# Four graph layers: edge codes turned between Q's products, constants moved between engines, half of the third layer's Q moved into its attention

### What does this kernel compute?

```
L0: bias = -1e9, 0 on the diagonal; bias[dst, src] = edge_weight   (the last of equal edges counts)
    q, k, v = split(x @ Wqkv.T + b);  attention with 8 heads of 64 over scores + bias;  two layernorms, a 512x512 product
L1: x @ wc + mean over edges of (x @ wn) + bias
L2: scores[n, h, m] = q.k / 8, -1e9 where no edge;  softmax over the HEADS h;  out[n, h] = sum_m attn * v[m, h]
    h1 = layernorm(x + out @ Wo + b);  layernorm(h1 + relu(h1 @ W1 + b1) @ W2 + b2)
L3: concat(x, mean of neighbours) @ W.T + b
```

### What does the change do?

- GpSimd makes identity, pads, two iota columns, iota_2, the 16-bit identity, ones and eps in one run, without the wait for the edge casts. The zeroing of A_SD and W_SD and the diagonal move behind the ten distances.
- ScalarE writes the four constant columns, and the right code from the bits; VectorE writes the left code only.
- TensorE's front: Q's k = 0; then round 0, blocks 0 and 1 of k = 1, round 1, blocks 2 and 3 of k = 1, and so with k = 2, the spread of bases standing ahead of round 3; then k = 3. VectorE takes rounds 1 and 2 later among its small steps and round 3 behind the base subtraction.
- Third layer: Q's weights go to WA's second part (free since the first layer's attention). QT2 makes the first 256 queries only. The others are made in units 0 to 3 behind `others_out` (`later_queries`, one block a unit, in banks 2 and 3), and ScalarE evicts them behind the unit's exponential; TensorE waits for all four ahead of unit 4's scores.

The declarations of the new semaphores are left out; eight leading blanks are cut.

```diff
@@ -181,7 +181,8 @@
...
 probs = G[:, :].rearrange("p (k n) -> p k n", n=N)
-wqk2 = G[:, 0:4096].rearrange("p (w k n) -> p w k n", w=2, k=NB)
+wk2 = G[:, 0:2048].rearrange("p (k n) -> p k n", k=NB)
+wq2 = WA[:, 1, :, :]
 wcn = G[:, 8192:12288].rearrange("p (w k n) -> p w k n", w=2, k=NB)
@@ -399,8 +405,8 @@
...
     sp.dma_start(wcn[:, 0, :, :], blocks(a["wc"])).then_inc(loads["wcn"], 16)
-    for k, w in enumerate(("wq2", "wk2")):
-        sp.dma_start(wqk2[:, k, :, :], blocks(a[w])).then_inc(loads["wqk2"], 16)
+    sp.dma_start(wq2, blocks(a["wq2"])).then_inc(loads["wqk2"], 16)
+    sp.dma_start(wk2, blocks(a["wk2"])).then_inc(loads["wqk2"], 16)
     wait_full(sp, ("WO", NB - 1))
@@ -432,36 +438,27 @@
...
                        pattern=[[-1, P]], channel_multiplier=1).then_inc(consts, 1)
...
-    pool.wait_ge(edges_float, 2)
+    def pairs(code):
+        return code.rearrange("p t k -> p (t k)").bitcast(FP32).rearrange("p (t k) -> p t k", k=16)
+    pool.memset(pairs(code_l)[:, :, 9:16], 0.0).then_inc(pads_cleared, 1)
+    pool.memset(pairs(code_r)[:, :, 9:16], 0.0).then_inc(pads_cleared, 1)
+    pool.wait_ge(pads_cleared, 2)
+    def column(code, k):
+        return code[:, :, k].rearrange("p (g j i) -> p g j i", j=2, i=4)
+    pool.iota(column(code_l, CODE + 1), pattern=[[0, NT // 8], [-P, 2], [0, 4]], base=0, channel_multiplier=-1,
+              allow_small_or_imprecise_dtypes=True).then_inc(code_column, 1)
+    pool.iota(column(code_r, CODE), pattern=[[0, NT // 8], [P, 2], [0, 4]], base=0, channel_multiplier=1,
+              allow_small_or_imprecise_dtypes=True).then_inc(code_column, 1)
+    pool.iota(iota_2[:, :, :], pattern=[[1, P], [0, 2]], base=0, channel_multiplier=0,
+              allow_small_or_imprecise_dtypes=True).then_inc(consts, 1)
+    pool.wait_ge(consts, 1)
+    pool.tensor_copy(ident_16[:, :], ident[:, :]).then_inc(consts, 1)
     pool.memset(ones_row[:, :], 1.0).then_inc(consts, 1)
     pool.memset(eps[:, :], EPS).then_inc(consts, 1)
-    pool.wait_ge(consts, 1)
-    pool.tensor_copy(ident_16[:, :], ident[:, :]).then_inc(consts, 1)
-    pool.memset(code_l[:, :, CODE], 1.0).then_inc(consts, 1)
...
-    pool.wait_ge(code_ready, 2)
-    pool.memset(A_SD[:, :, :], 0.0).then_inc(zeroed, 1)
...
@@ -475,6 +472,12 @@
...
                                [P, GI, P, 2]), ALU.subtract).then_inc(key_distance, 1)
+    pool.memset(A_SD[:, :, :], 0.0).then_inc(zeroed, 1)
+    link(pool.memset(W_SD[:, :, :], NEG))
+    for b in range(NB):
+        pool.affine_select(out=W_SD[:, b, :], in_=W_SD[:, b, :], compare_op=ALU.not_equal, fill=0.0,
+                           base=b * P, pattern=[[-1, N]], channel_multiplier=1).then_inc(diag_set, 1)
+    pool.iota(window_i[:, :], pattern=[[WIN, NWIN]], base=0, channel_multiplier=0).then_inc(zeroed, 1)
     pool.wait_ge(base_ready, 1)
@@ -550,6 +553,14 @@
...
 def _(act):
+    act.wait_ge(consts, 1)
+    act.wait_ge(pads_cleared, 2)
+    for code, k, value in ((code_l, CODE, 1.0), (code_l, CODE + 2, 1.0), (code_r, CODE + 1, 1.0),
+                           (code_r, CODE + 2, -CODE * BIT * BIT)):
+        act.activation(code[:, :, k], ident[:, :], ACT.Copy, bias=value, scale=0.0).then_inc(code_column, 1)
+    act.wait_ge(bits_ready, 1)
+    act.activation(code_r[:, :, 0:CODE], bits_i[:, :, 0:CODE], ACT.Copy, bias=-BIT,
+                   scale=2.0 * BIT).then_inc(code_ready, 1)
     act.wait_ge(loads["col"], 16)
@@ -691,7 +702,7 @@
...
     for b in range(NB):
-        evac(("QT2", b), QB[:, b, :], bias=q0s[:, 1, b:b + 1], scale=SCALE)
+        evac(("QT2", b), QB[:, b, 0:UN], bias=q0s[:, 1, b:b + 1], scale=SCALE, src=lambda t: t[:, 0:UN])
@@ -724,6 +735,10 @@
...
         exp2(u)
+        if u < NB:
+            act.wait_ge(query_full, u + 1)
+            act.activation(QB[:, u, UN:N], bank[2 + u % 2][:, 0:UN], ACT.Identity, bias=q0s[:, 1, u:u + 1],
+                           scale=SCALE).then_inc(query_taken, 1)
         if u:
@@ -783,17 +798,16 @@
...
                                  ALU.bitwise_and)
-    link(last)
+    last.then_inc(bits_ready, 1)
+    dve.wait_ge(bits_ready, 1)
     dve.tensor_scalar(code_l[:, :, 0:CODE], bits_i[:, :, 0:CODE], 2.0 * BIT, -BIT, ALU.mult,
-                      ALU.add).then_inc(code_ready, 1)
-    dve.tensor_scalar(code_r[:, :, 0:CODE], bits_i[:, :, 0:CODE], 2.0 * BIT, -BIT, ALU.mult,
                       ALU.add).then_inc(code_ready, 1)
...
     link(dve.tensor_copy(lo_key, lo_i))
-    dve.wait_ge(consts, 11)
+    dve.wait_ge(consts, 5)
@@ -824,11 +838,10 @@
...
     link(dve.tensor_copy(packed_i[:, :], quarter[:, :, GI - 1]))
-    take_codes(1)
     for q in reversed(range(GI - 1)):
...
         link(dve.tensor_tensor(packed_i[:, :], packed_i[:, :], quarter[:, :, q], ALU.bitwise_or))
-    take_codes(2)
+    take_codes(1)
     link(dve.tensor_scalar(base_i[:, :], base_i[:, :], 2, None, ALU.logical_shift_left))
@@ -836,13 +849,14 @@
...
                       ALU.is_gt).then_inc(base_ready, 1)
-    take_codes(3)
+    take_codes(2)
     dve.wait_ge(base_spread, 1)
...
     link(dve.tensor_tensor(column_key, dst_rel, hiT, ALU.add))
+    take_codes(3)
@@ -1229,35 +1243,45 @@
...
-    def turn_codes():
...
+    def turn_codes(r):
+        for i, (code, taken) in enumerate(((code_l, rows_l_ready), (code_r, rows_r_ready))):
+            if r:
+                pe.wait_ge(taken, r)
+            by_tile = code.rearrange("p (t i) k -> p t (i k)", i=4)
+            for t in range(8):
+                last = nc.tensor.transpose(turned_codes[i][:, t * P:(t + 1) * P], by_tile[:, r * 8 + t, :],
+                                           ident_16[:, :])
+            last.then_inc(codes_turned, 1)
+    def query_part(k, b):
+        t = claim(("QT", b))
+        last = nc.tensor.matmul(t[:, :], cols(WA[:, 0, :, :], k, b), XT[:, k, :], start=(k == 0),
+                                stop=(k == NB - 1))
+        if k == NB - 1:
+            last.then_inc(ring_full, 1)
     for k in range(NB):
-        if k == NB - 1:
-            turn_codes()
         pe.wait_ge(loads[f"xT_{k}"], 16)
         pe.wait_ge(loads[f"wq0_{k}"], 16)
-        for b in range(NB):
-            t = claim(("QT", b))
-            last = nc.tensor.matmul(t[:, :], cols(WA[:, 0, :, :], k, b), XT[:, k, :], start=(k == 0),
-                                    stop=(k == NB - 1))
-            if k == NB - 1:
-                last.then_inc(ring_full, 1)
-    pe.wait_ge(base_ready, 1)
-    nc.tensor.matmul(bank[3][:, 2 * P:2 * P + NG], ones_row[:, :], base_row[:, 0:NG], start=True,
-                     stop=True).then_inc(base_spread, 1)
+        if k == 1:
+            pe.wait_ge(consts, 3)
+            pe.wait_ge(code_column, 6)
+            pe.wait_ge(code_ready, 2)
+        if k in (0, NB - 1):
+            for b in range(NB):
+                query_part(k, b)
+        else:
+            for half in range(2):
+                r = (k - 1) * 2 + half
+                if r == 3:
+                    pe.wait_ge(consts, 4)
+                    pe.wait_ge(base_ready, 1)
+                    nc.tensor.matmul(bank[3][:, 2 * P:2 * P + NG], ones_row[:, :], base_row[:, 0:NG],
+                                     start=True, stop=True).then_inc(base_spread, 1)
+                turn_codes(r)
+                for b in range(2 * half, 2 * half + 2):
+                    query_part(k, b)
     pe.wait_ge(loads["wk0"], 16)
@@ -1420,9 +1444,21 @@
...
     for b in range(NB):
-        product(("KT2", b), lambda k: cols(wqk2[:, 1, :, :], k, b), lambda k: XT[:, k, :])
-    for b in range(NB):
-        product(("QT2", b), lambda k: cols(wqk2[:, 0, :, :], k, b), lambda k: XT[:, k, :])
+        product(("KT2", b), lambda k: cols(wk2, k, b), lambda k: XT[:, k, :])
+    for b in range(NB):
+        t = claim(("QT2", b))
+        for k in range(NB):
+            last = nc.tensor.matmul(t[:, 0:UN], cols(wq2, k, b), XT[:, k, 0:UN], start=(k == 0),
+                                    stop=(k == NB - 1))
+        last.then_inc(ring_full, 1)
+    def later_queries(b):
+        if b >= 2:
+            pe.wait_ge(query_taken, b - 1)
+        for k in range(NB):
+            last = nc.tensor.matmul(bank[2 + b % 2][:, 0:UN], cols(wq2, k, b), XT[:, k, UN:N], start=(k == 0),
+                                    stop=(k == NB - 1))
+        last.then_inc(query_full, 1)
@@ -1480,8 +1516,12 @@
...
     for u in range(NU):
+        if u == NB:
+            pe.wait_ge(query_taken, NB)
         scores(u)
         others_out(u)
+        if u < NB:
+            later_queries(u)
         if u == NU - 1:
...
             side_product(0)
```

More of the change, by code:

```diff
@@ L304, in gnn_program @@
         consts = sem("consts")
+        pads_cleared = sem("pads_cleared")
+        code_column = sem("code_column")
+        bits_ready = sem("bits_ready")
         zeroed = sem("zeroed")
@@ L332, in gnn_program @@
         soft_exp = sem("soft_exp")
+        query_full = sem("query_full")
+        query_taken = sem("query_taken")
         side_full = sem("side_full")
```

(23 more changed lines are left out.)

### What did one profiled run look like?

One profiled execution on the slowest core, in us unless ns is written; L12 is line 12 of the kernel. 1 busy time (PEld: TensorE's weight loads), 2 busy tenths in 40 slices (PEclk: granted clock), 3 DMA queues, 4 the chain that ended last, 5 costly groups with the idle time before them and its releaser, 6 DMA issues.

```text
span 519.9 us, 6791 instructions
## 1 busy us (share of the span) xinstructions
PE 463.9 (89%) x2153; PEld 274.4 (53%) x2153; DVE 323.7 (62%) x653; ACT 181.5 (35%) x352; POOL 151.0 (29%) x161
## 2 busy tenths in 40 slices
PE   6769999999689999998999999757898799998995
PEld 2422256665558998443444444545553587443442
DVE  7978989899968774787125200489998700267115
ACT  1259677665448762112101021242343232002010
POOL 5449034433350024132003500246633400003000
PEclk9988999999887999998999999899999999999998
DMA  7700000000044008152400020000002100000002
GB/s 256 264 2 0 1 1 2 2 1 2 2 149 177 1 2 314 57 196 82 141 0 0 5 77 0 0 1 0 1 1 90 73 1 0 1 0 0 0 1 81
DMA packets 13601, 25.80 MB, mean 50 GB/s; under 512 B 896, under 2 KB 1280, under 8 KB 13568
## 3 DMA queue, kind: packets, MB, share of 16 engines
q1 hardware_dynamic: 13568, 25.38, 14.1%
HBM read 24.33 MB, written 1.05 MB: 49 GB/s over the span
## 4 chain that ended last, share of the span: by engine, by line
PE 58%; DVE 32%; issue 4%; ACT 3%; DVEq 2%; DMA 0%; POOL 0%; POOLq 0%; SPq 0%; ACTq 0%
PE ring L1207 32%; PE banks L1376 5%; PE ring L1213 4%; DVE G L1158 4%; DVE G L1152 4%; DVE G L1169 4%; DVE HH L879 3%; PE ring L1476 3%; PE banks L1476 3%; PE banks L1316 2%; PE ring L1286 2%; DVE X L861 2%; DVE W_SD L905 2%; PE ring L1460 1%; DVE st L1024 1%
## 5 line engine op out<-in xcount | busy, mean ns | idle before, releaser
L1207 PE MATMUL ring<-G,WA 128*128 128x512 f32 x160 | 71.9, 605 | 3.1 <-ACT WA L562 2.5
L500 POOL TENSOR_TENSOR RB<-X,vec 128x512 f32<-128x512 f32 x16 | 21.1, 1328 | 148.1 <-DVE X L1049 110.1
L1207 PEld LDWEIGHTS ring<-G,WA 128*128 128x128 f32 x160 | 30.4, 194 | 39.5 <-issue 36.8
L470 POOL TENSOR_TENSOR A_SD<-A_SD,HH 128x128 f32 x64 | 32.0, 500 | 63.4 <-ACT HH L622 55.4
L1316 PE MATMUL banks<-RB,WB 128*128 128x128 f32 x256 | 45.6, 304 | 0.0
L1053 DVE TENSOR_TENSOR HH<-ring,RB 128x512 f32<-128x512 f32 x14 | 9.6, 686 | 53.1 <-PE ring L1207 53.1
L1152 DVE TENSOR_REDUCE G<-ring 128x256 f32<-128x2048 f32 x8 | 18.3, 2292 | 36.0 <-PE ring L1460 35.8
L576 ACT ACTIVATE sd<-mv,eps 128x1 f32<-128x1 f32 x32 | 9.4, 294 | 86.9 <-DVE mv L1029 86.9
L1316 PEld LDWEIGHTS banks<-RB,WB 128*128 128x128 f32 x256 | 37.1, 206 | 0.0
L562 ACT ACTIVATE WA<-ring 128x512 f32<-128x512 f32 x40 | 23.2, 591 | 35.6 <-PE ring L1213 35.6
L534 POOL TENSOR_TENSOR G<-G 128x1024 f32<-128x1024 f32 x7 | 16.5, 2358 | 59.9 <-ACT G L698 44.7
(11 more groups left out here) (195 smaller groups left out, 910.4 us busy)
## 6 DMA issues: line engine op xcount, KB each, us to landing
WA<-in_wqkv SPq DMA_DIRECT2D x2, 1024.0 KB, 8.5
WB<-in_wo SPq DMA_DIRECT2D x2, 1024.0 KB, 6.7
WC<-in_w SPq DMA_DIRECT2D x2, 1024.0 KB, 7.9
G<-in_w SPq DMA_DIRECT2D x1, 2048.0 KB, 10.4
G<-in_w SPq DMA_DIRECT2D x2, 1024.0 KB, 6.8
WA<-in_xT SPq DMA_DIRECT2D x4, 256.0 KB, 4.9
WA<-in_wqkv SPq DMA_DIRECT2D x4, 256.0 KB, 5.1
vec<-in_g SPq DMA_DIRECT2D x4, 256.0 KB, 7.9
```

Source lines behind the costliest of these rows:

```text
L470: pool.tensor_tensor(win, win, cnt_g[:, q, :, :], ALU.add).then_inc(group_added, 1)
L500: pool.tensor_tensor(out_, x_, vec[:, slot[vector], :], ALU.add).then_inc(resid_ready, 1)
L1207: last = nc.tensor.matmul(t[:, :], lhs(k), rhs_(k), start=(k == 0), stop=(k == n_k - 1))
```

### What were the times without the change?

| | |
|---|---|
| Median of 3 runs | 522.73 us (519.99 to 523.94) |
| Profiled execution | 521.94 us, span 519.9 us |
| PE busy | 463.9 us (89%) |
| DVE busy | 323.7 us (62%) |
| ACT busy | 181.5 us (35%) |
| POOL busy | 151.0 us (29%) |
| Mean granted TensorE clock | 0.971 |

### What was predicted before the run?

No engine bounds the kernel throughout: TensorE's products and VectorE's passes take turns. From 521.94 us, 6.8 (front) and 6.9 (third layer) come off, giving 508.2; with 0.4 added for the median, 508.6, range 504.5 to 514.5.

### What happened to the run time?

Change in run time: -2.8%.

The kernel after took 507.88 us (median of 4 runs, 504.81 to 509.55) against 521.36 us before: ratio 0.9716, 95% interval [0.9676, 0.9756]. Its profiled execution took 509.55 us with a span of 507.6.

The account below looks back on a forecast made before the run.

Parts of the forecast that it names:

- Step 1: Front, GpSimd without its wait: source cast held to 6.0, key cast 0.25 instead of 3.25; 0.8 us gained.
- rival A: Front: the cast slips in between GpSimd's instructions, or the iotas start late; 506.9 us, chance 0.25.
- Step 2: Front: the right code on ScalarE costs about 2.15 us, codes complete at 13.8; the constant columns cost nothing.
- Step 3: TensorE's front: k = 0 alone first takes about 6.3 us, ends at 14.3 and so starts round 0, against 19.25.
- Step 4: TensorE's front: from round 0 to Q's end 15.1 us, ending at 29.4, with rounds not waiting for copies.
- Rival D: Front: interleaving hides nothing, the rounds wait for row copies; 3.1 us lost, 511.7 us, chance 0.13.
- Step 5: Front's pair reductions: begin at 30.6 instead of 35.7, TensorE last, and end at 59.3; 6.8 us gained.
- Step 6: GpSimd's zeroing behind ten distance steps: done at about 52, VectorE asks at about 60; no cost.
- Third layer: Q and attention: 7.0 us gained ahead of attention, 1.7 in unit 1's scores, 1.8 lost at unit 4; net 6.9.
- Unit 4's stall: Third layer's attention: VectorE waits 1.8 us (3.5 at the lower clock) because ScalarE evicts the last block behind unit 3's exponential.
- rival B: Front as forecast, but TensorE runs at the lower clock level in units 1 and 4 of attention; 512.0 us, chance 0.20.
- Rival C: Front: short k = 0 and pauses keep TensorE's clock slow through the interleaved stretch, doubling its 15.1 us; 523.7 us, chance 0.04.

Follow-up runs that it names:

- wait_for_casts: The kernel after, but GpSimd waits for both edge casts ahead of its iotas, as before; ratio 0.9699 to the kernel before.
- zero_early: The kernel after, but the zeroing of A_SD and W_SD stands behind both codes, ahead of GpSimd's distances, as before; 510.82 us, ratio 0.9787 to the kernel before.
- gap_again: Second execution of the kernel after changed so that unit 0 makes no later Q and unit 1 makes blocks 0 and 1; no time or ratio given.
- interleave_only: The kernel before with only TensorE's interleaved front order, early base spread and moved code copies; GpSimd, ScalarE, both codes and third layer as before; ratio 0.9984.

### Why was the prediction right, point by point?

It forecast 508.6 and the time is 507.88. The mechanisms held, but that the sum came out within 1 us is partly luck: misses of opposite sign cancel. The front gave 1.2 us more than forecast, the third layer 1.0 less, and the hidden product took 1.7 that the sum does not contain; the profiled execution, 509.55, lies 1.3 above the 508.2 forecast for it.

- Step 1, the cast held to 6.0: 5.77. The key cast 0.25: 0.23. Against rival A, three iotas held the cast as one; wait_for_casts prices the hold at 1.3 us. The Trainium skill's lock for a whole instruction (SBUF — State Buffer, "Who interferes with whom") agrees with the hold, but the cast did not get in between the iotas.
- Step 2, ScalarE's code at 2.15 us: 2.13.
- Step 3 was mis-sized: k = 0 took 5.06, not 6.3, and ended at 12.7. Fewer of its passes were slow: from 10.80 us on their weight loads come 0.43 us apart, in the kernel before only from 11.96 on; why is not shown. So the code set round 0 after all, at 13.60 instead of 14.3, with TensorE idle 0.93 us.
- Step 4, 15.1 us to Q's end and no waits: about 14.7, none over 0.5 us. Rival D is out.
- Step 5, pairs at 30.6, TensorE last: 29.49, with VectorE idle 1.46 us before them. The front gained 8.0, not 6.8; 0.7 of the difference stems from the earlier round 0, the rest from step 4.
- Step 6, the late zeroing without cost: done at 50.55, VectorE's next wait was not for it. zero_early shows what its old place would have cost.
- Third layer: 7.0 ahead of attention, measured 15.1 at unit 0's scores less 8.06 at K's products, 7.0. Unit 1's scores 2.00 as forecast; gap_again says that this was likely rather than sure.
- Unit 4's stall is real, with its mechanism. Forecast 1.8: where its scores ran at 2.0 (zero_early, gap_again) the gap was 1.71 and 1.72. In the kernel after they took 3.13 at a granted clock of 0.62 and the gap was 2.84, half of rival B. That is no accident of this trace: of the seven traces with this wait, five have scores of 2.42 to 3.13 in unit 4, so part of what unit 1 gains is given back there. So net 5.9 in this trace instead of 6.9.

8.0 and 5.9 make 13.9; the trace lost 1.7 in the hidden product, and its 12.3 of span stands beside 13.5 between the medians. Rival C's clock came true, but in interleave_only, not here.

### What carries over to other kernels?

Two halves of a rearrangement can each be worth about 1 us or nothing, and together 8: interleaving TensorE's small rounds with products gained nothing where the codes came late and VectorE's first copy only at 21.45 (interleave_only), and kept 5.5 of the 8.0 us where the zeroing put the first two copies off to 16.39 and 20.59 (zero_early, whose pairs end at 60.65). Before filling a gap of one engine, look at where the filler's eviction stands in the next engine's list: one line of order in ScalarE's loop made a stall of 1.7 to 2.8 us. And an instruction on GpSimd that "costs nothing" has to be placed by what VectorE does meanwhile, not by when its result is needed.

### What was not expected of the hardware?

A VectorE cast issued at 3.44 us waited through three GpSimd iotas to 5.77 (the last ended at 5.69), without getting in between; a tensor_scalar under two long memsets (L792) got in between: it ended at 17.00, where the first memset ended at 16.92 and the second ran from 16.86 to 18.74. TensorE's granted clock differs between executions of one kernel: mean 0.974 at a span of 507.6 and 0.988 at 504.9, for the kernel after; a few microseconds of its scatter go with that, and they hid effects of 1 to 3 us which the traces show plainly.
